# Weight folds as wide products in one group, idle products moved in TensorE's waits, and the order of the output's last pieces

## The edit

- The folds at four places become one step, `folds`, before the first transposes to channels: the shift is repeated over 32 columns and is the stationary side, the weights of all five are the moving side, 128 to 512 columns wide, into four row groups of one bank. It waits for all three weight transfers. VectorE copies the bank, and `biases` picks the results into columns by products with four columns of the identity, between k's first and second tile of half 0. The q and k biases are added only after it.
- ScalarE writes the repeated shifts before it splits the weights. The transfer of wl is issued ahead of the late constants.
- Idle products: see `KEEP_CLOCK`. The key of `bkl` no longer matches a use, so its five are dropped; five are added behind layer 1's group sums.
- `to_tokens` finishes one bank before it starts the other, in both layers; layer 1's transposes back to channels, and their split, are made in pieces of 256 pixels for 512.
- `weigh_projection` alternates the two column halves of one bank. The last products for the 64-channel tail come before those for the 128 channels, and so do their additions and stores.

```diff
-KEEP_CLOCK = {("gn", 0): 2, ("in", 0, 0): 4, ("bk", 0, 0): 9, ("gn", 1): 10, ("in2", 0, 0): 10,
+KEEP_CLOCK = {("gn", 0): 2, ("in", 0, 0): 4, ("bk", 0, 0): 1, ("bk", 1, 0): 5, ("gn", 1): 9, ("in2", 0, 0): 7,
               ("bkl", 0, 0): 5, ("proj", Q0, 0): 6, ("proj", VT, 0): 8}
+KEEP_BEHIND_SUMS = 5
-PE_STEPS = [("fold", "qk"), ("in", 0), ("in", 1), ("bk", 0), ("fold", "v"), ("fold", "w1", 0), ("bk", 1), ("k", 0, 0),
+PE_STEPS = [("in", 0), ("in", 1), ("folds", 0), ("bk", 0), ("bk", 1), ("k", 0, 0), ("biases", 0),
             ("k", 0, 1), ("q", 0, 0), ("q", 0, 1), ("k", 1, 0), ("S", 0, 3), ("S", 0, 2), ("k", 1, 1), ("S", 0, 0),
...
-            ("PT", 1, 3), ("xh", 0, 0), ("PT", 1, 1), ("xh", 0, 1), ("O", 1, 0), ("O", 1, 1), ("fold", "w1", 1),
+            ("PT", 1, 3), ("xh", 0, 0), ("PT", 1, 1), ("xh", 0, 1), ("O", 1, 0), ("O", 1, 1),
...
-            ("out", 1, 0), ("fold", "wl")]
+            ("out", 1, 0)]
...
             sy.dma_start(w1_in[:, :, :], w1_in_d).then_inc(c_w1, 16)
+            sy.dma_start(wl_in[:, :, :], wl_in_d).then_inc(c_wl, 16)
             sy.dma_start(late[:, :], late_in).then_inc(c_late, 16)
             sy.dma_start(wp1[:, :], wp1_in).then_inc(c_late, 16)
-            sy.dma_start(wl_in[:, :, :], wl_in_d).then_inc(c_wl, 16)
...
+            def fold_rows(step):
+                bank = ps.claim(pe, step)
+                pe.wait_ge(s_rows, 2)
+                pe.wait_ge(c_wqkv, 16)
+                pe.wait_ge(c_w1, 16)
+                pe.wait_ge(c_wl, 16)
+                for kt in range(2):
+                    for j, (n, w) in enumerate(((0, wqkv_in), (1, w1_in), (2, wl_in))):
+                        mm(bank[32 * j:32 * j + 32, :], shift_rows[:, n, kt, :], w[:, kt, 0:512], start=(kt == 0), stop=(kt == 1))
+                    mm(bank[96:128, 0:256], shift_rows[:, 1, kt, :], w1_in[:, kt, 512:768], start=(kt == 0), stop=(kt == 1))
+                for at, n, src in ((256, 2, wl_in[:, :, 512:640]), (384, 0, wv_in[:, :, 0:C0])):
+                    for kt in range(2):
+                        last = mm(bank[96:128, at:at + 128], shift_rows[:, n, kt, :], src[:, kt, :], start=(kt == 0), stop=(kt == 1))
+                last.then_inc(ps.filled(step), 1)
+            def spread_biases(step):
+                bank = ps.claim(pe, step)
+                ps.wait_taken(pe, ("folds", 0))
+                for c in range(4):
+                    mm(bank[:, 4 * c:4 * c + 4], folded[:, 128 * c:128 * c + 128], ident[:, 0:128:32])
+                mm(bank[0:C1, 16:17], wv_in[:, 0, C0:C], vec[:, V_E1:V_E1 + 1], stop=False)
+                mm(bank[0:C1, 16:17], wv_in[:, 1, C0:C], shifts[:, 0:1], start=False).then_inc(ps.filled(step), 1)
...
+                if layer:
+                    idle = ps.claim(pe, ("in2", 0, 1))
+                    for _ in range(KEEP_BEHIND_SUMS):
+                        mm(idle[:, 0:128], ident, ident)
...
+            def quarters_to_channels(hf):
+                for j in range(2):
+                    both = [claim(("bkl", hf, j, kt)) for kt in range(2)]
+                    ps.wait_taken(pe, ("in2", hf, j))
+                    for kt, (n, cols) in enumerate(((C0, slice(0, C0)), (C1, slice(C0, C)))):
+                        for b in range(2):
+                            last = pe.transpose(both[kt][0:n, 128 * b:128 * b + 128], hn[:, hf, 2 * j + b, cols], ident)
+                        last.then_inc(ps.filled(("bkl", hf, j, kt)), 1)
...
             pe.wait_ge(s_tailw, 2)
-            add(*tail_terms, lambda hf: ("lp", 1), stop=True)
+            ps.wait_taken(pe, ("lp", 1))
             add_tail(lambda hf: tail_w[:, hf, C0:C], tail_terms[1], stop=True).then_inc(ps.filled(("y", "tail")), 1)
+            add(*tail_terms, stop=True)
...
             act.wait_ge(c_first, 16)
+            copy(shift_rows[:, :, 0, :], vec[:, V_E1:V_EL + 1:V_E2 - V_E1].unsqueeze(2).broadcast_to([128, 3, 32])).then_inc(s_rows, 1)
+            act.wait_ge(s_shifts, 2)
+            copy(shift_rows[:, :, 1, :], shifts[:, :].unsqueeze(2).broadcast_to([128, 3, 32])).then_inc(s_rows, 1)
             for what in ("wq", "wk", "wv"):
                 upper_weights(what)
```

More of the change, by code:

```diff
@@ L125 @@
              ("hid", 1, 1), ("hid", 1, 2), ("hid", 1, 3), ("hid", 1, 4), ("hid", 1, 5)]
-DVE_STEPS = [("fold", "qk"), ("lower", "wq"), ("lower", "wk"), ("in", 0), ("in", 1), ("bk", 0), ("fold", "w1", 0),
[1 row of a table removed]
+DVE_STEPS = [("lower", "wq"), ("lower", "wk"), ("in", 0), ("in", 1), ("folds", 0), ("bk", 0),
[1 row of a table added]
              ("S", 0, 1), ("v", 1), ("v", 0), ("S", 1, 0), ("S", 1, 2), ("S", 1, 1), ("S", 1, 3), ("O", 0, 1),
              ("O", 0, 0), ("fold", "proj"), ("lower", "w1"), ("xh", 0, 0), ("xh", 0, 1), ("O", 1, 0), ("O", 1, 1),
[1 row of a table removed]
[1 row of a table added]
              ("hid", 0, 2), ("hid", 0, 3), ("hid", 0, 4), ("hid", 0, 5), ("bk2", 1), ("out", 0, 0), ("hid", 1, 0),
              ("hid", 1, 1), ("hid", 1, 2), ("hid", 1, 3), ("hid", 1, 4), ("hid", 1, 5), ("out", 0, 1), ("out", 1, 1),
-             ("out", 1, 0), ("fold", "wl")]
+             ("out", 1, 0)]
 S_PAIRS = {(0, 0): 1, (0, 3): 2, (1, 2): 0, (1, 3): 1}
@@ L254, in swin_and_channel_attention @@
         table_probe = sb("table_probe", [128, 2])
+        shift_rows = sb("shift_rows", [128, 3, 2, 32])
         nb = sb("nb", [128, 2, BLK])
@@ L281, in swin_and_channel_attention @@
         pts = sb("probabilities_t", [128, 2, RG, HT], F32, l0a)
+        folded = sb("folded_rows", [128, 512], F32, l0a)
         wqkv_in = sb("wqkv_in", [128, 2, WQKV], F32, l0a)
@@ L342, in swin_and_channel_attention @@
         ps.add(range(8), [("gn", 0)] + [use for step in PE_STEPS for use in step_uses(step)] + [("gn", 1)])
-        ps.add(range(8), [("in2", hf, j) for hf in range(2) for j in range(2)] + [("bkl", 0, kt) for kt in range(2)]
-               + [("proj", *p) for p in PROJ_EARLY] + [("bkl", 1, kt) for kt in range(2)] + [("proj", *p) for p in PROJ_LATE])
+        ps.add(range(8), [("in2", hf, j) for hf in range(2) for j in range(2)] + [("bkl", 0, j, kt) for j in range(2) for kt in range(2)]
+               + [("proj", *p) for p in PROJ_EARLY] + [("bkl", 1, j, kt) for j in range(2) for kt in range(2)] + [("proj", *p) for p in PROJ_LATE])
         ps.add((3, 4, 5), [("cv", V0, 0), ("cv", V0, 1), ("cv", VT, 0)])
@@ L360, in swin_and_channel_attention @@
         s_zero1 = sem("layer1_zeros_set")
-        s_bias = sem("biases_folded")
+        s_rows = sem("shift_rows_ready")
         s_vbias = sem("v_bias_ready")
@@ L445, in swin_and_channel_attention @@
         HALVES = range(2)
+        QT = HT // 2
         SQUARES_AT, POOL_AT = 16, 13
@@ L482, in _ @@
             n = 0
-            for dst, src in ((y[0:C0, :], X0), (y[C0:C, :], X1)):
+            for dst, src in ((y[C0:C, :], X1), (y[0:C0, :], X0)):
                 for hf in HALVES:
@@ L596, in fold @@
                 bank, what = ps.claim(pe, step), step[1]
[L597 to L621, removed]
                 if what == "proj":
-                    pe.wait_ge(s_vbias, 1)
-                    ps.wait_taken(pe, ("fold", "v"))
+                    ps.wait_taken(pe, ("biases", 0))
                     pe.wait_ge(c_late, 16 * N_LATE)
@@ L652, in to_tokens @@
                     pe.wait_ge(*ready)
[L653 to L660, removed]
+                for j in range(2):
+                    for blk in (2 * j, 2 * j + 1):
+                        cols, at = slice(128 * blk, 128 * blk + 128), C * (blk % 2)
+                        pe.transpose(both[j][:, at:at + C0], src0[:, hf, cols], ident)
+                    for blk in (2 * j, 2 * j + 1):
+                        cols, at = slice(128 * blk, 128 * blk + 128), C * (blk % 2)
+                        last = pe.transpose(both[j][:, at + C0:at + C], src1[:, hf, cols], ident[0:C1, 0:C1])
+                    last.then_inc(ps.filled((kind, hf, j)), 1)
             def to_channels(kind, hf, src, normalised):
@@ L685, in l0 @@
                     fold(step)
+                if kind == "folds":
+                    fold_rows(step)
+                if kind == "biases":
+                    spread_biases(step)
                 if kind == "in":
@@ L810, in project @@
                 bank = claim(use)
-                for kt in range(2):
-                    ps.wait_taken(pe, ("bkl", hf, kt))
+                for j in range(2):
+                    for kt in range(2):
+                        ps.wait_taken(pe, ("bkl", hf, j, kt))
                 pix = slice(HT * hf, HT * hf + HT)
@@ L898, in weigh_projection @@
                 mm(bank[:, 0:C], a1[:, 0:C0], wps[:, 1, :], start=False)
-                for own in (slice(0, 64), slice(64, 128)):
-                    mm(bank[own, C:2 * C], a0[:, C0:C], wps[:, 0, :], stop=False)
-                    last = mm(bank[own, C:2 * C], a1[:, C0:C], wps[:, 1, :], start=False)
+                for k, a in enumerate((a0, a1)):
```

(49 more changed lines are left out.)

## The program it belongs to

```python
# layer 0: shifted-window attention and an MLP; layer 1: channel attention
x = x + _L0_conv_ref(_gn(x), ...)
x = x + _L1_conv_ref(_gn(x), ...)

def _L0_conv_ref(x, ...):                       # x: 8 x 192 x 32 x 32, per core 192 x 1024
    win = layernorm(windows_of_8x8(roll(x)), ln1_g, ln1_b)
    q, k, v = split(win @ qkv_w + qkv_b)        # 8 heads of 24
    out = softmax(q * SCALE @ k.T) @ v
    xh = unroll(out @ proj_w + proj_b) + x_skip
    h = layernorm(xh, ln2_g, ln2_b)
    h = gelu(h @ mlp_w1 + mlp_b1) @ mlp_w2 + mlp_b2

def _L1_conv_ref(x, ...):
    xn = (x - mu) / sqrt(var + 1e-05) * ln_w + ln_b
    qkv = dwconv3x3(einsum('bchw,oc->bohw', xn, w_qkv))
    attn = relu(normalised(q) @ normalised(k).T * temperature)
    LP = relu(pooled and resized v)
    HP = dwconv 3x3, 5x5, 7x7 of v
    out = (Ch ** -0.5 * attn @ v + normalised(q) * HP + LP) projected by w_proj
```

## Baseline

| | us |
|---|---|
| median of 3 runs | 187.26 (186.04 to 187.34) |
| the profiled execution | 187.42 |
| its span on the core shown | 185.6 |
| PE / DVE / ACT / POOL busy | 168.8 / 141.7 / 100.1 / 78.0 |

### Profiler output for the unedited kernel

One profiled execution on the slowest core, in us unless ns is written; L12 is line 12 of the kernel. 1 busy time (PEld: TensorE's weight loads), 2 busy tenths in 40 slices (PEclk: granted clock), 3 DMA queues, 4 the chain that ended last, 5 costly groups with the idle time before them and its releaser, 6 DMA issues. The chain is left out here.

```text
span 185.6 us, 3788 instructions; the slowest of 8 cores (183.8 to 185.6 us)
## 1 busy us (share of the span) xinstructions
PE 168.8 (91%) x1430; PEld 126.6 (68%) x1430; DVE 141.7 (76%) x329; ACT 100.1 (54%) x209; POOL 78.0 (42%) x141
## 2 busy tenths in 40 slices
PE   0199999999999999999999959999999999999991
PEld 0199997789889998887799748786346833385320
DVE  0636964399997889788882773999999989999423
ACT  0059356618775769344000386268999993965300
POOL 8110499940611212002601360000999999994000
PEclk9999996999999999999999999999999999999999
DMA  5999300000000000000000000002024910000005
GB/s 153 253 307 316 88 5 0 2 4 4 4 0 4 0 4 0 0 2 0 0 4 0 0 0 4 0 0 68 5 59 112 206 32 4 2 0 0 0 0 170
DMA packets 2627, 8.38 MB, mean 45 GB/s; under 512 B 393, under 2 KB 542, under 8 KB 2610
## 3 DMA queue, kind: packets, MB, share of 16 engines
q1 hardware_dynamic: 2610, 8.15, 16.3%
HBM read 5.17 MB, written 0.79 MB: 32 GB/s over the span
## 5 line engine op out<-in xcount | busy, mean ns | idle before, releaser
L592 PE MATMUL bank<-first_constants 128*128 128x128 f32 x108 | 17.3, 322 | 8.5 <-DMA first_constants<-in_first 8.5
L592 PEld LDWEIGHTS bank<-first_constants 128*128 128x128 f32 x108 | 15.8, 230 | 8.7 <-DMA first_constants<-in_first 8.5
L522 POOL TENSOR_TENSOR rs<-ve,neg_half 128x2 f32<-128x2 f32 x12 | 8.5, 706 | 26.0 <-DVE ve L1293 25.6
L573 POOL TENSOR_TENSOR image<-image,h 128x512 f32<-128x512 f32 x8 | 10.0, 1273 | 19.9 <-ACT h L1164 19.8
L1511 DVE SCALAR_TENSOR_TENSOR bank<-vt_padded,first_constants,bank 128x512 f32<-128x512 f32 x22 | 14.8, 746 | 0.0
L1086 ACT ACTIVATE hid<-bank,bias 128x512 f32<-128x512 f32 x12 | 8.1, 684 | 8.3 <-PE bank L592 8.2
L1489 DVE SCALAR_TENSOR_TENSOR image<-raw,first_constants,image 128x512 f32<-128x512 f32 x16 | 10.9, 745 | 0.1
L1004 ACT ACTIVATE h<-X,gnb,grs 128x512 f32<-128x512 f32 x2 | 1.5, 807 | 15.9 <-POOL gnb L515 15.9
L573 POOL TENSOR_TENSOR image<-image,hp 128x512 f32<-128x512 f32 x8 | 10.0, 1273 | 0.0
L583 POOL TENSOR_TENSOR hp_tail<-hp_tail,h 128x512 f32<-128x512 f32 x7 | 9.2, 1314 | 0.7
L592 PE MATMUL bank<-both,w1s 128*128 128x512 f32 x24 | 9.3, 390 | 0.0
(11 more groups left out here) (272 smaller groups left out, 522.4 us busy)
## 6 DMA issues: line engine op xcount, KB each, us to landing
late_constants<-in_late SPq DMA_DIRECT2D x1, 996.0 KB
w_in<-in_w SPq DMA_DIRECT2D x1, 768.0 KB, 10.8
wqkv_in<-in_wqkv SPq DMA_DIRECT2D x1, 704.0 KB, 9.1
wl_in<-in_wl SPq DMA_DIRECT2D x1, 640.0 KB, 13.8
v_edges<-v_padded SPq DMA_DIRECT2D x2, 315.0 KB, 5.4
v_edges<-v_padded SPq DMA_DIRECT2D x2, 288.0 KB, 3.7
X<-in_x SPq DMA_DIRECT2D x1, 512.0 KB, 4.8
out_y<-X SPq DMA_DIRECT2D x2, 256.0 KB, 2.1
```

The source lines that it names most:

```text
L522: chain.done(gp.tensor_tensor(rs[:, h, own], ve[:, h, own], neg_half[:, own], ALU.pow))
L573: gp.tensor_tensor(dst, dst, image(products[n % RING]), ALU.add).then_inc(taps_kq, 1)
L592: return pe.matmul(dst, lhsT, rhs, start=start, stop=stop, skip_group_check=True)
```

## Measured

Run time went down by 0.64%.

The changed kernel takes 186.00 us (median of 13 runs, 185.00 to 186.66), the kernel before 187.34 us (13 runs). The ratio is 0.9936, with a 95% interval of 0.9913 to 0.9959: 1.2 us faster, where 4.4 were forecast. The profiled execution took 186.02 us, with a span of 184.2 us on the core shown (core 5; the core shown of before is core 0).

What follows compares the result with a forecast made beforehand. The prediction took the change to act where TensorE's queue holds the next step back and on chains of short steps across engines. Its gains summed to 4.5 us, giving 182.9 us, range 180.4 to 185.6.

Steps and rivals of the forecast that it cites:

- the gain at the group sums between the layers: Between the layers: without the wl fold and one idle product ahead, the sums start earlier; 1.4 us with VectorE's copy gone.
- the term for layer 1's entry: Layer 1's entry: one transpose bank complete sooner (0.3 us) and conversions overlapping in 256-pixel pieces (0.7 us), so 1.0 us gained.
- the terms behind the sums: Gains forecast after the group sums: 1.0 us in layer 1's entry and 0.7 us at the end.
- Layer 0's entry: Start of layer 0, called the uncertain part: transposes start about 15.0 instead of 16.67 us; 1.0 us taken for all.
- The wide folds: Layer 0's entry: cost TensorE about 3 us, or about 5 at the slow pace, replacing 4.2 us of idle products.
- The bias selections: Layer 0's entry, after k's first tile: they add some 1.5 us and hold back the q and k biases.
- The half-clock stretch: Layer 0's entry, near 28 us: slow-clock stretch worth about 1.3 us that may go as well.
- The fold for w1: Middle of layer 0: this fold takes 1.2 us of TensorE, some of it hidden; 0.4 us gained.
- One bank of transposes sooner: Layer 1's entry: one bank of transposes is complete sooner, 0.3 us gained.
- The pieces: Layer 1's entry: 0.69 us conversions of 512 pixels overlap in pieces of 256, 0.7 us gained.
- The end: Output: one addition of 0.69 us behind the last product instead of two in 1.41 us, 0.7 us gained.
- strongest way to slower: Wide folds take some 13 us, not 5, and layer 1's entry clock falls: about 190 us; slower by over 1%: 0.04.

## Review

### Why the prediction was wrong

The forecast was 182.9 us, 180.4 to 185.6; 186.0 us was measured. The direction was right, and so was the gain at the group sums between the layers. What failed is the term for layer 1's entry, a gain of 1.0 us: from the group sums to the first convolution the change lost 1.56 us.

**The main cause: the change slowed the stretch behind the group sums by 1.2 us, where the forecast had 1.7 us of gain there (1.0 in layer 1's entry, 0.7 at the output).** By the median of the 8 cores the way from the sums to the first projection went from 11.67 to 11.92 us, from there to the first convolution from 14.79 to 16.10, and from there to the end from 59.46 to 59.06: 1.16 us more in all. Two side effects of cutting layer 1's transposes into pieces of 256 pixels did it:

- *The clock.* The five idle products that TensorE made ahead of those transposes were listed under a key that no longer matches the smaller pieces, so they vanished. Behind 2.6 us of other transposes TensorE then had nothing to do for 1.48 us, did transposes for 0.63 us and again nothing for 0.45. Its granted clock went from 1.00 to 0.50 (from 2.4 to 1.2 GHz) at about 105.7 us, and fell so on all 8 cores. The six idle products ahead of the first projection then took 2.77 us and not 1.50, and the projection started 1.24 us after its data. With the five products put back the clock stayed at 1.00, the way from the sums to the first projection took 11.06 to 11.09 us on every core, 0.8 less than the changed kernel's median, and the kernel took 185.0 us, a ratio of 0.9865 to the kernel before in place of 0.9936. The Trainium skill, "TensorE: Matmul & The Clock Gate", in "What's actually happening", describes a gate between 1.2 and 2.4 GHz that follows how busy the engine has been; the rows of these two kernels agree with that.
- *The banks.* Four more uses of the eight PSUM banks, dealt out in turn, put the last projection into the bank that the first convolution writes. TensorE waited 0.89 us for ScalarE to read it, and VectorE's wait for the sums of squares rose from 0.5 to 1.4 us on all 8 cores. With the deal started at bank 4 both waits were gone and the way from the first projection to the convolution was 0.93 us shorter; alone that gave 185.7 us, too near to 186.0 to tell by time. Together with the five idle products it gave 183.9 us, 1.1 us less than those alone, with intervals apart.

With both repairs the ratio is 0.9804, 3.7 us of 187.3: most of the 4.4 us that were forecast were there to be had. By the median core 3.0 of them come ahead of the sums, where 2.8 were forecast, and 0.7 behind them, where 1.7 were: even repaired, the terms behind the sums were too large. With the old halves of 512 pixels in place of the pieces the ratio was 0.9814.

Point by point, from the traces of core 0 before and core 5 after (a lead is by how much earlier the same step comes in the changed kernel; cores of one kernel differ by up to 2 us in when they reach the sums, but the medians of all 8 give leads of 1.3 us at the first row maximum and 3.1 at the sums as well):

- *Layer 0's entry, 1.0 us forecast, 1.3 found, in part by luck.* The forecast had the first transposes at about 15.0 us, when ScalarE's g would be there; they came at 14.53. But g's first piece could not have been there at 15.0: g started at 15.15 in the kernel before. It started at 13.41 in the changed one, mainly since ScalarE's table load of 1.28 us, which stood at 11.55 us ahead of its work on the weights, now stands at 0.73, where ScalarE would only wait for data; 0.44 us more are the weights, which landed sooner on this core. The forecast did not have this step. The wide folds took 3.57 us, from 18.62 to 22.19, where 5 were forecast at the slow pace: the small last products ran beside the wide ones. The bias selections held (1.5 forecast, 28.37 to 29.80 = 1.43 found). The half-clock stretch did go: the granted clock was 0.50 from 28.8 to 31.2 us before and is 1.00 from 27.4 to 30.8 now, and what that gives about pays for the bias selections: from k's first product to the first row maximum it is 8.4 us now and was 8.3. No run took any of these parts by itself.
- *The fold for w1 (a norm's shift times these weights) in the attention, 0.4 forecast, 0.2 found*: VectorE's lead grows from 1.32 us at the first row maximum to 1.53 behind the fold's place.
- *The group sums, 1.4 forecast, 1.43 found*: the lead goes from 1.54 to 2.97 us. In the kernel before with only the fold for wl moved away from there, into the attention, the sums also followed the statistics within 0.06 us, where 1.35 us lay between before.
- *One bank of transposes sooner, 0.3 forecast, 0.2 found*: the first normalisation leads by 3.19 us.
- *The pieces, 0.7 forecast, 0.5 found up to the lower parts* (lead 3.68), and close to nothing at the end: with both repairs in place, pieces are ahead of halves by 0.48 us at the first projection and by 0.1 at the convolution. The forecast counted the half ahead of the first projection and forgot the other: there the four subtractions hold VectorE for 1.77 us where two took 1.40.
- *The end, 0.7 forecast, 0.75 found up to the last addition*, of which the store takes some back: its last pieces are of 256 KB and took 2.7 us to land, where 128 KB took 2.3. With the order undone the last stretch was 0.34 us longer, so the end was overstated by about half.
- *The clock was seen, and not priced.* The forecast named the clock's fall in layer 1's entry, but only inside its strongest way to slower, tied to slow wide folds, and gave it nothing in the sum and little in the range. The diff showed that ten idle instructions, 1.38 us, would be missing in a wait of 2.3 us. The bank deal was not looked at.

### What to carry to other kernels

Where idle products keep a clock up, a wait that loses them has to be priced like an added instruction, and a table keyed by step names loses entries without a word when the steps are cut up. Where buffers are dealt out in turn, adding a use moves all later ones: follow the last use of each buffer to the next stage's first before counting any gain. A trace cut into stretches at common marks, taken over all cores, showed both losses, where the time of the bank repair alone could not. And a step that lands where it was forecast may have come there another way: ask the trace what released it before calling the forecast right.

### What the runs showed of the hardware

- Products of one moving column show as busy in the records, and twice the granted clock fell behind a run of them. With the folds for w1 and wl one behind the other in the attention, 3.48 us of them without a gap, it fell to 0.50 behind them on 7 of 8 cores; on core 6, with the same products, it stayed at 1.00, and the way from there to the group sums took 39.10 us where five of the others took 40.7 to 40.8. In layer 0's entry of the kernel before, 2.2 us of such products end at 27.3 us, and the granted clock is 0.50 at 28.8. That the one-column products, and not the transposes behind them, make the clock fall was not tested. Stretches of TensorE in layer 0's entry:

```profile
25.11:27.30 2.19, 2.19 (x23) 1.00 0.03 7
27.30:28.79 1.49, 1.44 (x10) 0.72 0.02 5
28.79:31.20 2.41, 2.41 (x8) 0.50 0.00 0
```

- Four products of 32 output rows each, into four row groups of a bank, run side by side. In TensorE's timeline of the kernel after the first four start within 0.02 us and the next round begins 0.85 us later:

```profile
18.62 1.06 PE L596 MATMUL bank<-wqkv_in,shift_rows 128*32 128x512 f32 x1
...
18.62 1.06 PE L596 MATMUL bank<-w_in,shift_rows 128*32 128x512 f32 x1
...
18.63 1.06 PE L596 MATMUL bank<-wl_in,shift_rows 128*32 128x512 f32 x1
...
18.64 1.06 PE L596 MATMUL bank<-w_in,shift_rows 128*32 128x256 f32 x2
...
19.47 1.06 PE L596 MATMUL bank<-wqkv_in,shift_rows 128*32 128x512 f32 x1
```

  The Trainium skill, "TensorE: Matmul & The Clock Gate", in "Part 3: Packing small matmuls — row/col tiling", says that products placed on different tiles of the array run concurrently; these rows agree.
- The granted clock is printed as 1.00 from the start of the execution, but up to about 24 us the idle instructions run at half pace: 4.21 us for 18 from 20.15 us on in the kernel before, 0.23 us each, and 1.38 us for 10, 0.14 each, in layer 1's entry of the kernel with the five products back. In these traces the clock's row ahead of its first change does not tell the pace; like products do.
